# Window attention on eight cores: the idle TensorE products of two pipeline steps left out

## What was changed

The number of idle products at the end of a unit is chosen by which lags have an item. Before, a step with an item in attention had one product in each of its six units. Now a step in which projection, attention and output all have an item (`v = 4` and `v = 5`) has none. The case of six products, for a step with an item in projection and none in attention, does not occur in a pipeline that starts at `v = 3`, so its disappearance changes nothing. Steps 3, 6 and 7 keep theirs: 6, 6 and 12 products. Of 36 products 12 go; nothing else is moved.

```diff
                     if t >= 2:
                         turn_heads(m, t - 2)
-                keep_warm(nc, value_ps, k.ident, 1 if at(3) else 6 if at(2) else 4 if t < MLP_AT else 0)
+                keep_warm(nc, value_ps, k.ident, 0 if at(4) and at(2) else 1 if at(3) else 4 if t < MLP_AT else 0)
             for m in at(4):
                 mlp2(m)
```

## The program it belongs to

```python
...
y = _layernorm(x, ln1_g, ln1_b)            # x: (images, 32, 32, 96)
win = _win_part(roll(y), 8)                # windows of 8 x 8 tokens
q, k, v = split(win @ qkv_w.T + qkv_b)     # 6 heads of 16
attn = softmax(q @ k.T * scale + bias + mask)
x = x + roll_back(_win_rev((attn @ v) @ proj_w.T + proj_b))
m = _layernorm(x, ln2_g, ln2_b)
return x + gelu(m @ mlp_w1.T + mlp_b1) @ mlp_w2.T + mlp_b2
...
```

## Baseline

| | |
|---|---|
| time, median of 2 runs | 710.05 us (708.24 to 711.86) |
| the profiled execution's own time | 711.92 us |
| its span on the slowest core (core 2) | 710.1 us |
| spans of the eight cores | 697.0 to 710.1 us |
| PE busy | 568.5 us, 80% of the span |
| DVE busy | 524.6 us, 74% |
| POOL busy | 361.6 us, 51% |
| ACT busy | 319.8 us, 45% |
| chain that ended last | DVE 28%, PE 17%, issue 17% |
| idle products of the attention stage (line 198) | 72 records, 13.8 us busy |

### Profiler output for the unedited kernel

How to read it: one execution, slowest core, us unless ns; L and a number is a source line. 1 busy time by engine, 2 the same in 40 slices (tenths; PEclk the granted TensorE clock), 3 DMA queues, 4 the chain that set the end, 5 groups by cost and what they waited for, 6 DMA issues and landing times.

```text
span 710.1 us, 10371 instructions; the slowest of 8 cores (697.0 to 710.1 us)
## 1 busy us (share of the span) xinstructions
PE 568.5 (80%) x4054; PEld 305.8 (43%) x4054; DVE 524.6 (74%) x764; ACT 319.8 (45%) x423; POOL 361.6 (51%) x194
## 2 busy tenths in 40 slices
PE   0877537999977886989969967999965988898795
PEld 0456525765746821323323322333421334666564
DVE  3347953443477449999999999999999998776511
ACT  0218600333375163636836643846724915355341
POOL 4013311321100047999999996999978952231001
PEclk9995555999967898999998998999996999889969
DMA  6901045000002149962227890201111100000000
GB/s 151 252 20 31 3 98 174 1 0 1 21 23 59 33 135 225 233 153 60 74 81 184 194 215 30 59 31 41 49 30 30 27 1 1 1 2 12 13 1 22
DMA packets 29137, 49.19 MB, mean 69 GB/s; under 512 B 18377, under 2 KB 19522, under 8 KB 28162
## 3 DMA queue, kind: packets, MB, share of 16 engines
q1 hardware_dynamic: 29090, 48.55, 27.1%
HBM read 43.51 MB, written 5.01 MB: 68 GB/s over the span
## 4 chain that ended last, share of the span: by engine, by line
DVE 28%; PE 17%; issue 17%; ACT 2%; POOL 0%; DVEq 0%; ACTq 0%
DVE s_banks L1569 11%; DVE s_state L1580 10%; PE s_banks L1394 4%; PE s_banks L1356 3%; PE s_banks L1927 2%; PE s_banks L1921 1%; PE s_banks L1351 1%; DVE w_bias L1733 1%; DVE w_peak L2071 1%; DVE s_c_rep L2067 1%; PE s_banks L1855 1%; DVE s_c_rep L2073 1%; ACT s_c_rep L2028 1%; DVE w_w_n_part L134 1%; PE s_banks L1835 1%
## 5 line engine op out<-in xcount | busy, mean ns | idle before, releaser
L1652 POOL TENSOR_TENSOR s_state<-s_state,s_c_rep 128x1024 f32<-128x1024 f32 x95 | 222.4, 2369 | 33.6 <-DVE s_state L1580 31.2
L1394 PE MATMUL s_banks<-s_state,ident 128*128 128x512 f32 x384 | 193.1, 635 | 0.9 <-POOL s_state L1652 0.9
L1580 DVE TENSOR_TENSOR_SCAN s_state<-s_decay,s_banks 128x1024 f32<-128x1024 f32 x74 | 169.2, 2287 | 2.6
L1394 PEld LDWEIGHTS s_banks<-s_state,ident 128*128 128x128 f32 x384 | 74.9, 201 | 106.5 <-issue 81.3
L1471 ACT ACTIVATE s_decay<-s_dt,s_a_neg 128x1024 f32<-128x1024 f32 x74 | 83.9, 1143 | 37.6 <-DVE s_state L1580 37.2
L1569 DVE TENSOR_TENSOR s_banks<-s_dx,s_banks 128x1024 f32<-128x1024 f32 x74 | 89.5, 1209 | 2.7 <-PE s_banks L1351 1.9
L1351 PE MATMUL s_banks<-s_rows,s_sel 96*128 96x512 bf16 x140 | 45.6, 409 | 46.2 <-DVE s_state L1580 46.2
L1471 ACT ACTIVATE s_banks<-s_dt,s_a_neg 128x1024 f32<-128x1024 f32 x22 | 24.6, 1118 | 91.1 <-DVE s_state L1580 91.1
L1351 PEld LDWEIGHTS s_banks<-s_rows,s_sel 96*128 96x128 bf16 x140 | 12.0, 103 | 99.8 <-DVE s_state L1580 72.2
L1642 POOL TENSOR_TENSOR s_b_rep<-s_dx,s_b_rep 128x1024 f32<-128x1024 f32 x22 | 52.0, 2365 | 0.0
L1580 DVE TENSOR_TENSOR_SCAN s_state<-s_banks,s_b_rep 128x1024 f32<-128x1024 f32 x22 | 49.8, 2265 | 0.0
(11 more groups left out here) (247 smaller groups left out, 944.6 us busy)
## 6 DMA issues: line engine op xcount, KB each, us to landing
s_c_rep<-scratch_rows SPq DMA_DIRECT2D x128, 128.0 KB, 4.5
s_b_rep<-scratch_rows SPq DMA_DIRECT2D x88, 128.0 KB, 2.8
tw_chunk<-in_tw SPq DMA_DIRECT2D x5, 1152.0 KB, 18.4
tw_chunk<-in_tw SPq DMA_DIRECT2D x2, 1536.0 KB, 26.6
scratch_parts<-s_part SPq DMA_DIRECT2D x2, 768.0 KB, 4.5
scratch_rows<-s_rest SPq DMA_DIRECT2D x2, 512.0 KB, 3.2
x<-in_x SPq DMA_DIRECT2D x2, 384.0 KB, 4.0
scratch_mix<-b_acc SPq DMA_DIRECT2D x3, 256.0 KB, 2.6
```

The source lines that it names most:

```text
L1394: last = nc.tensor.matmul(ysum[:, half(h)], k.ident[:, :], state[:, t % RING, half(h)], start=(n == 0), stop=(n == NS - 1))
L1580: nc.vector.tensor_tensor_scan(state[:, t % RING, :], factor, term, 0.0, ALU.mult, ALU.add).then_inc(scanned, 1)
L1652: nc.gpsimd.tensor_tensor(state[:, t % RING, :], state[:, t % RING, :], c_rep[:, n, :], ALU.mult).then_inc(weighted, 1)
```

## A guess before measuring

The prediction took TensorE to set the pace most of the time in steps 4 and 5, with waits for VectorE's softmax and ScalarE's copies. It reckoned 710.05 - 1.35 = 708.7 us, 8 times in 10 between 705.5 and 713.0 us.

## Measured

Run time went up by 1.4%.

The kernel became slower. Its median is 721.38 us (11 runs) beside 712.07 us for the kernel before (10 runs): ratio 1.0138, 95% interval 1.0101 to 1.0174, so about 9.8 us.

What follows compares the result with a forecast made beforehand.

Steps and rivals of the forecast that it cites:

- Only products on the path to the end can pay, 1.35 us.: Steps 4 and 5: four of the 12 removed products lie on the chain, 0.48, 0.43, 0.22 and 0.22 us, together 1.35 us.
- The other eight fill time in which TensorE would have waited anyway.: Steps 4 and 5: removing the eight products off the chain only lengthens TensorE's idle time, such as 0.50 us after 635.75 us.
- The rival that the prediction named: Step 5, 655 to 666 us: more idle time halves TensorE's clock, adding 4.85 us, about 713.5 us; chance some 12 in 100.
- a gain of a few us: Step 4: a shift of the low-clock stretch could as well give a few us back; no separate chance given.
- The range: Whole kernel: time between 705.5 and 713.0 us, 8 times in 10, around the predicted 708.7 us.
- The chance of 0.96 for a time within 2%: Whole kernel: within 2% has chance 0.96, faster by over 2% 0.01, slower by over 2% 0.03.

## Looking back

### Why the prediction was wrong

**The main cause.** The kernel became slower, ratio 1.0138, because TensorE worked at half its clock for longer in the attention stage: 34.3 instead of 13.5 us from the start of step 4 (the first of the two changed steps), and in a second stretch 27.1 us, from the end of step 5 on, instead of 13.5 us in step 6. Over the steps, on the slowest core of each kernel, 7.8 us were lost in step 4, 2.2 in step 5 and 0.9 in steps 6 and 7. That the missing products are the cause is shown by runs that leave out a part: with step 4's alone left out TensorE was at half clock there for 34.1 us, ratio 1.0123; with step 5's alone left out the clock fell in step 5 for 24.0 us on seven of eight cores, ratio 1.0188.

**Only products on the path to the end can pay, 1.35 us.** The prediction took the four products that stood on the chain that ended last for time to be won. They did leave the chain. This was the step that failed: it subtracted their time and kept the granted clock of every stretch as it was, although the trace showed step 4 starting at half clock and coming back to full while these products ran. The three of them in step 4, 1.13 us of the 1.35 us, are what brings the clock back early: with these three alone out, the half-clock stretch of the step was 20.5 us; with these three kept and the other nine out, it was 13.6 us, as before. The ratio of 1.0142 with these three out is not their price in step 4, which grew by 2.1 us only; the rest of it is clock lost in the two steps behind.

**"The other eight fill time in which TensorE would have waited anyway."** As to waiting this was borne out for the last three of step 4: with them and step 5's six out and the first three kept, step 4 took 27.0 us, as on most cores before, and TensorE's last wait in it grew from 0.50 to 0.72 us. For step 5 it left out the clock: without that step's six products it fell there in the third of the six units on seven of eight cores, with step 4 just as before. What a filler is worth lies here not in its own time but in the clock of what stands behind it. The Trainium skill, "TensorE: Matmul & The Clock Gate", section "What's actually happening", puts it thus: "the default state is throttled, and activity releases the throttle." In step 4 this case agrees as to direction: 13.5 us at half clock with the products, 34.3 us without. The doubled products did not add to it: with them the next, unchanged step was at half clock for 34.2 us instead of 13.5.

**The rival that the prediction named: half clock in step 5, 713.5 us, 12 in 100.** That missing products would cost TensorE its clock was the right mechanism; its place, size and chance were not. It showed in step 4 first, where the prediction allowed only a gain of a few us, and there cost 7.8 us; in step 5 it cost 2.2 us, where 4.85 had been booked. The chance rested on the clock not having fallen in step 5 so far, but that was with the products in place, and so said nothing of a step without them.

**The range.** It ended at 713.0 us, below the rival's own 713.5 us; 721.38 us lies outside. Of the miss of 12.7 us, 2.0 are the start, 710.05 us from two runs where ten gave 712.07. The chance of 0.96 for a time within 2% fell to the case that came, since 1.38% is less than that, but not by the mechanism: the direction was wrong.

**What stays open.** Which of a few lengths a half-clock stretch takes. Products of full size brought the clock back in step 4, products of 32 by 16 columns instead of 128 by 128 in their place did not; in step 5 the small ones did as well. With two products per unit, the untouched step 6 was at half clock for 34.2 us instead of 13.5. No run here tells what decides it, and no amount of work that would hold the clock is claimed. One rival stands untested: that the products count by the time by which they put off the work behind them, and not by their own work. Against it, in the kernel before the clock fell 0.4 to 1.6 us ahead of the first transpose of step 4, depending on the core, and step 4 was at half clock for the same 13.5 us on all eight. For it, with step 5's products alone left out, the one core whose clock had fallen 0.87 us ahead, where it was 0.35 to 0.39 us on the others, got through the rest of the kernel in the time of before (90.2 us from step 4 to the end of the last MLP, the others 103.4).

### What to carry to other kernels

A product whose result nobody reads is not priced by its time on the chain: before taking it out, read the granted clock by stretches, and reckon the TensorE instructions behind it at both levels. Where a stretch starts at half clock and recovers on the way, ask what TensorE did while it recovered, and test the removal one step at a time: here each of two steps alone lost about as much as both, or more, so losses of single parts can't be added. Look at all cores, too: one core of eight can lose nothing in the very execution in which the others lose most. Doubling the products was no remedy either, so the number per unit has to be measured and not reasoned out.

### What the runs showed of the hardware

- A TensorE that the profile shows busy need not be at full clock: after the change it was recorded busy for 32.38 of 34.30 us, and the granted clock was 0.50 all the while; with the first three products of step 4 left out it was busy for 10.10 of 10.10 us at 0.50 in step 5. The Trainium skill, "TensorE: Matmul & The Clock Gate", section "What's actually happening", has a table in which the full clock follows a busy stretch; by the profile's busy time, in which the ends of matmuls are modelled, these runs differ, and the measurement decides.
- The half-clock stretches come in a few lengths that repeat on all cores within some tenths of a us: 13.5 us in step 4 of the kernel before on all eight cores, 34.1 to 34.3 us after the change on seven. Where a core misses the return, it misses long: one core of the kernel after stayed at half clock for 88.8 us (608.7 to 697.5).
- A fraction of a us between the work and the fall of the clock went with very different stretches at half clock. On four cores, each in another kernel, the clock fell about 0.4 us after the first transpose of step 4 and not ahead of it; they stayed at half clock for 88.8 us with all 12 products out, 68.3 us with small ones in their place, 47.8 us with the first three of step 4 out, and 6.8 us, with another fall of 3.4 us soon after, with all 12 doubled. The other cores of these kernels had 34.1, 34.1, 20.5 and 13.7 us there.
- The same instructions of step 6 ran with 13.7 us at half clock on one core and with 34.2 us on the other seven, in one execution of the kernel with doubled products.
